# Attention over a paged cache, sample mixing and a feed-forward layer on one core: the opening's index search and rotations rewritten, two groups of attention held at once, turns of the identity added

### Which function is being tuned?

```
# 0: attention over a paged cache (8 heads, 4 K/V heads, 32 features each)
q, k, v = x @ Wq.T, x @ Wk.T, x @ Wv.T              # by head
q, k = rope(rms(q) , pos), rope(rms(k), pos)        # pos = length of the sample + token
k_blocks[blk, :, off, :], v_blocks[blk, :, off, :] = k, v     # blk from the sample's block table
x = x + softmax(mask(q @ k_all.T / 16)) @ v_all @ Wo.T        # the last 128 positions only
# 1: each sample's tokens mixed by its condition's 32 x 32 weights
x = x + einsum('bct,bcd->bdt', x, w1[condition])
# 2: the same by its subject's weights, and a bias
x = x + einsum('bct,bcd->bdt', x, w2[subject]) + bias[..., None]
# 3: gated feed-forward layer, 256 -> 1024 -> 256, with the subject's adapters of rank 16
h = silu(x @ Wg + x @ Ag[subject] @ Bg[subject]) * (x @ Wu + x @ Au[subject] @ Bu[subject])
x = x + h @ Wd + h @ Ad[subject] @ Bd[subject]
```

### What does the change do?

The opening is written anew. Lengths are spread to the partitions by small matrix products instead of many small loads. Nine block slots for each sample are loaded instead of twelve, 72 blocks a tile. The last writers of all tiles are found in one search: products of 0/1 matrices (`later_same`, `alive`, `same`) leave, for every sample and slot, the writing row, in PSUM; one chain of shifts and one set of place products then makes the indices of all groups, so that `window_rows` and the trips through DRAM go. There are two buffers of rows in DRAM instead of four. K and Q are rotated straight out of PSUM into a cosine and a sine part. For Q these two are added on TensorE, by products with the identity that also turn them (`turn_q`), and the rms factor is no longer multiplied into Q but into the scale of the exponentials (`qscale`). The mixing matrices are placed as diagonal blocks by SP's DMAs, and the two of each sample are multiplied into one group at a time (`turn_first`).

Pair 0's attention has second copies of its buffers, so that its two groups overlap. Weights are split in eleven smaller pieces, and Wd is loaded in two halves behind the second mixing product. Turns of the identity stand at five places on TensorE: 12 ahead of the place products (L1305), 16 ahead of pair 0's keys (L1334), and 4, 18 and 18 in `START_ORDER` (L1542). The 16 ahead of LoRA go.

In the diff below `bank` is PSUM, `k` a table of constants with the identity in it, and "..." marks what is left out.

```diff
+OLD = 9
+SLOTS = 11
...
+    [("mask", 0), ("kt", 0), ("warm", 4, 7, 0), ("scores", 0), ("mask", 1), ("warm", 18, 7, 0), ("kt", 1), ("den", 0), ("first", 0), ("high", "a"), ("high", "g0"),
...
-    [("warm", 16, 2), ("use", "a"), "lora", "adapt", ("use", "gu0"), ("use", "b"), "gate0", ("winner", 2),
...
+SPLITS = ("a", "g0", "b0", "u0", "b1", "g1", "u1", "d0", "d1", "ad", "bd")
...
-            window_rows(0)
+            def mix_blocks():
+
+                sp.wait_ge(mix_out, 32)
+                for n, block in enumerate((first_bd, second_bd)):
+                    for s in range(GB):
+                        sp.dma_start(block[s * T:(s + 1) * T, :, s * T:(s + 1) * T],
+                                     mix_rows[n, :, :].rearrange("(g s) (c d) -> s c g d", s=GB, d=T)[s]
+                                     ).then_inc(mix_back, 16)
+
...
+            gate_up("g0", Wg, 0, lower)
             for a, src in enumerate((Bg, Bu)):
-                sp.dma_start(b_raw[:, a * FF:(a + 1) * FF], src.rearrange("n r f -> (n r) f")).then_inc(w_in["b"], 16)
-            window_rows(1)
-            gate_up(1)
...
+            sp.wait_ge(mixer_psum, 2)
+            for half in range(2):
+                sp.dma_start(d_raw[:, half * half_d:(half + 1) * half_d].rearrange("p (k d) -> p k d", k=NF // 2),
+                             Wd[half * FF // 2:(half + 1) * FF // 2, :].rearrange("(k p) f -> p k f", p=P)
+                             ).then_inc(w_in[f"d{half}"], 16)
...
-            window_rows(2)
-            scatter_rows(2)
-            window_rows(3)
-            scatter_rows(3)
+            for t in range(2, NT):
+                for r in R:
+                    sp.wait_ge(kv_in[r], 16 * (GB + 1) * (t - 1))
+                scatter_rows(t)
...
+            find_blocks(0)
+            pool.wait_ge(wtidx_ready, 1)
+            pool.indirect_dma_start(
+                wblk_i[:, :], None, table.rearrange("b (n o) -> (b n) o", o=1),
+                bass.IndirectOffsetOnAxis(ap=wtidx[:, :], axis=0)).then_inc(wblk_in, 16)
+            pool.wait_ge(blk_in[0], 16)
             load_blocks(0)
-            pool.wait_ge(mix_idx_in, 32)
...
             for r in R:
                 prepare(r, r)
+            load_blocks(1)
...
+            def square_q(i):
+
                 act.wait_ge(q_psum, i + 1)
-                act.copy(q_in_f[:, 2 * i:2 * i + 2, :].rearrange("p t c -> p (t c)"), bank[Q_BANKS[i]][:, :]
-                         ).then_inc(q_ready, 1)
+                act.wait_ge(ssum_ready, i + 1)
+                act.activation(sq[i % 2][:, :], bank[Q_BANKS[i]][:, :], ACT.Square).then_inc(sq_ready, 1)
...
+            dve.wait_ge(wrow_psum, 1)
+            dve.scalar_tensor_tensor(later_same[:, :], wblk_rows, wblk_f[:, 0:1], c9("later"), ALU.is_equal, ALU.mult
+                                     ).then_inc(later_ready, 1)
...
-            def find_winners(t):
-
-                then(dve.tensor_scalar(same[:, :], wid_all[:, :], blk_f[:, t:t + 1], None, ALU.is_equal))
-                then(dve.tensor_tensor(cand[:, :, :], wr_all[:, :, :], over(same[:, :], 1, BLOCK), ALU.mult))
-                then(dve.tensor_reduce(winner[:, :], cand[:, :, :], AX.X, ALU.max))
...
+            dve.wait_ge(rows_psum, 1)
+            won, own = small("rows", B), c3("own")
+            then(dve.scalar_tensor_tensor(moved_by[:, :], won, float(TILE_ROWS - 1), own, ALU.add, ALU.subtract))
+            then(dve.scalar_tensor_tensor(moved_by[:, :], won, 0.0, moved_by[:, :], ALU.is_gt, ALU.mult))
+            then(dve.tensor_tensor(rows[:, :], moved_by[:, :], own, ALU.add))
+            width = WIDTH
+            for k in (3, 2, 1, 0):
+                width -= 1 << k
+                last = dve.copy_predicated(rows[:, 0:width], over(bits[:, k], 1, width), rows[:, 1 << k:width + (1 << k)])
+                if k:
+                    then(last)
+            last.then_inc(shift_ready, 1)
...
+            def q_rotate(i):
+                dve.wait_ge(q_psum, NPAIR)
+                groups = slice(2 * i, 2 * i + 2)
+                products(by_head(q_sin[:, groups, :], H), by_head(q_cos[:, groups, :], H),
+                         by_head(bank[Q_BANKS[i]][:, :].rearrange("p (t c) -> p t c", t=2), H), 1, groups, H
+                         ).then_inc(q_used, 1)
...
+            dve.wait_ge(rms_ready, 3)
+            q_at = slice(NG * G, NG * (G + H))
+            then(dve.reciprocal(rstd[:, q_at], rms[:, q_at]))
+            q_rstd = rstd[:, q_at].rearrange("p (n h c e) -> p n h c e", h=GS, c=2, e=2)
+            for c in range(2):
+                for h in range(GS):
+                    last = dve.tensor_tensor(q_spread[:, h, :, :, :, c].rearrange("p e n s -> p n s e"),
+                                             over(q_rstd[:, :, h, c, :], 2, GB),
+                                             over(over(c1("sample"), 1, NG), 3, 2), ALU.mult)
+            last.then_inc(spread_ready, 1)
...
-                        dve.tensor_scalar(ntop[r][:, q], top[r][:, q], -SCALE, None, ALU.mult).then_inc(ntop_ready, 1)
+                        dve.scalar_tensor_tensor(ntop[r][:, q], top[r][:, q], -1.0, qscale[:, n, q], ALU.mult, ALU.mult
+                                                 ).then_inc(ntop_ready, 1)
...
+            def turn_q(i):
+
+                if i == 0:
+                    pe.wait_ge(k_used, 4)
+                pe.wait_ge(q_used, i + 1)
+                for n in range(2):
+                    for h in range(GS):
+                        dst = bank[QT_BANKS[i]][:, n * GS * P:(n + 1) * GS * P].rearrange(
+                            "p (s h t) -> p h s t", s=GB, h=GS)[:, h, :, :]
+                        for k, part in enumerate((q_cos, q_sin)):
+                            last = pe.matmul(dst, part[:, 2 * i + n, h * KH:(h + 1) * KH], ident, start=(k == 0),
+                                             stop=(k == 1))
+                last.then_inc(qt_psum, 1)
...
+            pe.wait_ge(same_ready, 1)
+            for j in range(SLOTS):
+                at = SMALL["rows"][1] + j * BLOCK
+                last = pe.matmul(bank[0][0:B, at:at + BLOCK], same[:, j, :, :].rearrange("w t b -> w (t b)"), alive[:, :],
                                  start=True, stop=True)
...
+            pe.wait_ge(k_used, 4)
+            for n in range(12):
+                pe.transpose(bank[4][:, 0:P], ident, ident)
+            pe.wait_ge(shift_ready, 1)
+            at = SMALL["place"][1]
+            pe.transpose(bank[0][:, at:at + B], rows[:, 0:P], ident[0:B, 0:B])
+            for s in range(GB):
+                last = pe.matmul(bank[0][s * T:(s + 1) * T, at + B:at + B + NG], rows[:, P:SPAN],
+                                 c3("group")[:, s * NG:(s + 1) * NG], start=True, stop=True, tile_position=(0, s * T))
+            last.then_inc(place_psum, 1)
...
+            pe.wait_ge(w_ready, 3)
+            for n in range(16):
+                pe.transpose(bank[7][:, 0:P], ident, ident)
...
+            def turn_first(half):
+
+                if half == 0:
+                    pe.wait_ge(mix_back, 2 * GB * 16)
+                    pe.wait_ge(top_ready, 2)
+                else:
+                    pe.wait_ge(x1_ready, 1)
...
+                        pe.wait_ge(w_ready, 3)
+                        if step[3]:
+                            pe.wait_ge(top_ready, step[3])
```

1014 lines of the change are left out of this document (511 added, 503 removed), and 10 rows, old and new, of the table FIRST_ORDER.

### Where does the old version spend its time?

How to read it: one execution, slowest core, us unless ns; L and a number is a source line. 1 busy time by engine, 2 the same in 40 slices (tenths; PEclk the granted TensorE clock), 3 DMA queues, 4 the chain that set the end, 5 groups by cost and what they waited for, 6 DMA issues and landing times.

```text
span 282.6 us, 5090 instructions
## 1 busy us (share of the span) xinstructions
PE 215.8 (76%) x1973; PEld 195.9 (69%) x1973; DVE 164.3 (58%) x492; ACT 107.7 (38%) x306; POOL 85.0 (30%) x93
## 2 busy tenths in 40 slices
PE   1679611875173886487599998999998999989996
PEld 1568510864162576386588888898988898979995
DVE  0498988854655379767638248448338546335432
ACT  0556504066337441541317126247126246122320
POOL 0462011672407783311714333324243003000000
PEclk9999965555577799758879999999999999999999
DMA  5747899996898992890398940120030000010001
GB/s 120 181 103 167 132 194 263 169 371 231 129 223 196 162 242 70 123 236 4 93 222 133 242 133 1 34 64 0 19 116 1 2 0 2 2 38 0 2 0 37
DMA packets 77969, 31.52 MB, mean 112 GB/s; under 512 B 69577, under 2 KB 74441, under 8 KB 77129
## 3 DMA queue, kind: packets, MB, share of 16 engines
q1 hardware_dynamic: 71456, 18.80, 31.0%
q0 software_dynamic: 3072, 11.81, 16.1%
q10 hardware_dynamic: 3416, 0.59, 1.3%
HBM read 22.51 MB, written 11.80 MB: 121 GB/s over the span
## 4 chain that ended last, share of the span: by engine, by line
PE 42%; DVE 24%; ACT 9%; DMA 7%; SPq 6%; issue 5%; POOL 5%; ACTq 1%; DVEq 0%; POOLq 0%
PE bank L1362 29%; DVE prob L1045 5%; SPq L507 4%; ACT prob L767 4%; PE bank L1311 3%; DMA len_b<-in_lens 3%; PE bank L1348 2%; POOL prob L627 2%; DMA near<-rows_of,near_i 2%; DVE row_b L968 2%; DMA rows_of<-far_probs 2%; SPq L499 2%; POOL far L613 2%; DVE gu_low L1143 2%; PE bank L1287 1%
## 5 line engine op out<-in xcount | busy, mean ns | idle before, releaser
L613 POOL DMA_INDIRECT far<-rows_of,far_i x32 | 36.8, 1149 | 37.5 <-PE bank L1335 14.4
L1362 PE MATMUL bank<-xf_high,gu_high 128*128 128x256 f32 x128 | 40.4, 316 | 0.0
L627 POOL TENSOR_TENSOR prob<-prob,rden 128x512 f32<-128x512 f32 x16 | 16.8, 1048 | 78.6 <-DVE rden L1056 78.6
L1362 PE MATMUL bank<-xf_high,gu_low 128*128 128x256 f32 x128 | 37.7, 295 | 0.0
L1362 PE MATMUL bank<-xf_low,gu_high 128*128 128x256 f32 x128 | 37.6, 294 | 0.0
L767 ACT ACTIVATE prob<-prob,ntop 128x160 f32<-128x160 f32 x64 | 26.5, 415 | 17.9 <-DVE ntop L1051 17.9
L1080 DVE SCALAR_TENSOR_TENSOR gs<-th,bank 128x256 f32<-128x256 f32 x32 | 13.4, 420 | 32.7 <-ACT th L802 32.3
L1362 PEld LDWEIGHTS bank<-xf_high,gu_high 128*128 128x128 f32 x128 | 25.8, 202 | 1.4 <-issue 0.9
L1362 PEld LDWEIGHTS bank<-xf_low,gu_high 128*128 128x128 f32 x128 | 25.9, 203 | 0.2
L1362 PEld LDWEIGHTS bank<-xf_high,gu_low 128*128 128x128 f32 x128 | 25.8, 201 | 0.0
L802 ACT ACTIVATE th<-bank 128x256 f32<-128x256 f32 x32 | 11.9, 379 | 33.3 <-PE bank L1362 33.3
(11 more groups left out here) (201 smaller groups left out, 560.0 us busy)
## 6 DMA issues: line engine op xcount, KB each, us to landing
rows_of<-early SPq DMA_DIRECT2D x32, 192.0 KB, 4.8
xs<-in_x SPq DMA_DIRECT2D x2, 512.0 KB, 7.3
rows_of<-far_probs SPq DMA_DIRECT2D x2, 512.0 KB, 7.3
gu_raw<-in_Wg SPq DMA_DIRECT2D x2, 512.0 KB, 6.9
gu_raw<-in_Wu SPq DMA_DIRECT2D x2, 512.0 KB, 7.3
d_raw<-in_Wd SPq DMA_DIRECT2D x1, 1024.0 KB, 9.4
out<-xs SPq DMA_DIRECT2D x8, 128.0 KB, 1.8
far<-rows_of,far_i POOLq DMA_INDIRECT x32, 2.9
```

The lines of the kernel that those rows point to most:

```text
L613: pool.indirect_dma_start(far[r][:, s, :], None, rows_of[t], bass.IndirectOffsetOnAxis(ap=far_i[:, GB * n + s:GB * n + s + 1], axis=0)).th ...
L627: pool.tensor_tensor(v, v, over(scale, 2, P), ALU.mult).then_inc(prob_ready, 1)
L1362: last = pe.matmul(dst, w[a], x[b], start=start and n == 0, stop=stop and n == 2)
```

### How fast was the old version?

| | |
|---|---|
| device time, three runs | 284.97 us median (284.14 to 288.67) |
| the profiled execution | 284.45 us, its span 282.6 us |
| mean granted TensorE clock | 0.879 of full speed |
| busy | PE 215.8, DVE 164.3, ACT 107.7, POOL 85.0 us |

### What did the forecast say?

Bound: the chain of waits, movable only in the first 165.46 us. Keys at 56, attention 26 and first feed-forward pair 57 reach 139; with the rest unchanged the span is 256.1, plus 1.85 makes 258 us, range 247 to 275.

### What happened to the run time?

Run time went down by 7.1%.

The changed kernel takes **264.10 us** (median of 4 runs, 262.81 to 265.24) against 284.56 us for the kernel before on the same chip (283.81 to 288.67): a ratio of **0.929, 95% interval 0.922 to 0.935**. The forecast was 258, with a range of 247 to 275. The profiled execution took 263.52 us, its span is 261.7.

The account below looks back on a forecast made before the run.

Parts of the forecast that it names:

- Q's bursts paced by DVE: Sign of being right, in the opening: Q's products come in four bursts of 1.9 us between 43 and 54.
- a gather that lands at 53 to 57: Sign of being right, in the opening: the first gather lands then, within 2 us of the first key turn.
- the probabilities of group 3 behind a gather: Sign of being wrong, in the first feed-forward pair: POOL's probabilities of group 3 stand behind a gather.
- Rows, gather and places: Opening: K blocks load at about 13, places ready at 40.4, gather in at 54.6, pair 0's keys turn at 56.
- the start of the V/K products: Opening, behind some thirty DVE steps from 9.7 on: estimated at 16.8 us.
- Q: Opening: four parts of 16 instructions, 1.9 us a part, 7.6 in all, with DVE setting the pace.
- the rival at 3.6 us a part: Opening: turning Q costs 3.6 us a part, keys turn at 61, sum 263; chance 0.04.
- Pair 0's attention: From the first key turn to LoRA: a chain of ACT's with both groups held at once, 26 us against 37.0.
- First feed-forward pair: From the first LoRA to the second pair's: 57 us against 64.1, both index waits gone.
- the late loads: Rival, first feed-forward pair: group 3's probabilities wait on POOL behind group 4's gather; 10 us gives 268; chance 0.15.
- Loop and what follows: From the second pair's LoRA to the end: order kept, a loop pair still takes 42.9 us.
- The rival that TensorE would stay at 1.2 GHz up to LoRA: Half clock from the places to LoRA: keys at 63, attention 31, first pair 59, giving 272; chance 0.14.

Follow-up runs that it names:

- e4: The changed kernel with a constant scale in the exponentials instead of a column of factors, Q's rms factor left out of the computation: 259.7 us, ratio 0.903.
- e8: The changed kernel with SP sending the third scatter ahead of Ad and Bd instead of behind them: 257.9 us, ratio 0.899.
- e10: The changed kernel with the third scatter ahead of Ad and Bd and the half splits of g1 and u1 later: 254.1 us, ratio 0.888.
- e7: The changed kernel with pair 0's attention taking one group at a time again, second buffers, splits and identity turns kept: 264.3 us, ratio 0.922.
- e9: The kernel before the change with one of tile 1's four shifts, the other three left out of the computation: ratio 0.997 to the kernel before.
- e1: The changed kernel without any of the 68 identity turns: 262.6 us, ratio 0.917.
- e12: e10 without the 12 identity turns ahead of the places and the 16 ahead of pair 0's keys, the 40 in the attention kept: 255.0 us, ratio 0.889.
- e11: e10 without any of the 68 identity turns: 256.5 us, ratio 0.896.
- e3: The changed kernel with the half splits of g1 and u1 moved behind the turned probabilities of group 2: 262.8 us, ratio 0.917.
- e2: The changed kernel with group 4's gather and tile 3's block loads issued behind group 3's probabilities on POOL: 258.2 us, ratio 0.898.

### Why was the prediction right, and where its steps were off?

The time lies within the range and moved the way that was said. That it lies so near the 258 is in part luck: the keys came 4.6 us early, the four later stages together 10.2 late. Of the signs that were named, LoRA's start (79.1) and the two bursts of exponentials 7.1 us apart came. Q's bursts paced by DVE, a gather that lands at 53 to 57, a next pair of 55 to 59 and a loop of 42.9 did not, and one sign of being wrong came, the probabilities of group 3 behind a gather. By its steps:

**Rows, gather and places: right in kind, the places early by 2.4 us, the keys by 4.6.** K blocks load at 11.59 (13 was said), the places are ready at 37.97 (40.4), the keys turn at 51.4 (56). One microsecond of the rest is the one that was added for whichever end is late. The term that was off most is the start of the V/K products, the one estimate without a row: 13.37, not 16.8. What then bounds the places is a wait that the prediction did not name: TensorE stands for the table lookups of tiles 1 to 3, which now go behind the block loads (24.23 in the chain).

**Q: the size right, the pace wrong.** An instruction took 0.118 us at full clock, between the 0.112 and 0.119 of the prediction, and a part 1.9. So the rival at 3.6 us a part fell, and with it the sum by the Trainium skill's page "TensorE: Matmul & The Clock Gate", section Terms, by which an fp32 product would cost four times a turn: the 16 identity turns took 1.91 us, 0.119 each, and a product of two instructions 0.236. The gap ahead of the first part was 2.26 us (2.6 was said), the clock fell behind it, and the first part took 3.64. DVE did not pace the parts: after that slow one there was no gap left between them.

**Pair 0's attention: 27.8 for 26.** The chain is ACT's, as said, but two terms were off. The exponentials were mis-sized: 4.15 us a burst, since their scale is now read from a column, which costs the stage 0.6 us at equal clock (e4 against e8 and e10). Some 1.4 us are the stretch at half clock, which the sum did not have, and which e8 and e10 did not have either. The prediction left open what the gain of 9.3 us comes from. Holding two groups at once gives some 2 (e7), the shift's absence some 1.4 (e9), the turns 1.6 to 2.1 at the clock of 0.94 that the changed kernel had (e1; e12 against e11). The rest, some four, was not taken apart: reciprocals that POOL gets by halves, the half splits, and the full clock that TensorE brings along from Q's products are candidates, and none of them was tried alone.

**First feed-forward pair: the step that failed, 63.3 for 57.** The forecast gave the late loads a chance of 0.15 and left them out of its sum. They came: POOL's probabilities of group 3 stood behind a gather that waited for the third scatter, itself behind Ad, by the mechanism and at the place that the rival gave. They were 4.6 us late, not 10, and the clock fell to 0.5 behind the wait, which the rival did not charge. The sum from LoRA to the first turned probabilities was off too, 21.3 for 19.5 (its own terms, 17.6 and 0.95 and 1.15, make 19.7), with 0.75 of it in the longer burst. Both waits in one pair hid one another: shortening the first alone gave nothing (e3), removing the second alone 3.4 to 3.9 us (e2, e8), both together 7 (e10).

**Loop and what follows: said unchanged, 0.9 us a pair longer, and 1.2 from the third LoRA to the end.** This term was missing altogether: the scale of the exponentials again (e4: 42.8, and 74.3 to the end).

**The clock.** The rival that TensorE would stay at 1.2 GHz up to LoRA fell, as did the one behind it. The Trainium skill's page "TensorE: Matmul & The Clock Gate", section "Part 4: PE-mode transpose", says that matmuls in transpose mode do not count as busy for the clock. If the turns here are in that mode, which the trace does not name, the runs decide against the page: with 40 turns in its waits the stage showed 0.94 and 1.00 (e12, e10), without them 0.77 (e11). But the runs also say that at the time of the change the turns bought nothing that the time shows (0.917 with and without), since a wait for a transfer stood behind them.

### What carries over to other kernels?

When a change makes one stage earlier, walk each transfer queue that the next stage needs, in order, and ask which entry was hidden by the old lateness: here one large load ahead of a scatter on SP's queue gave back about a fifth of the gain (0.917 against 0.899 without it). A wait that ends at a time set by a transfer swallows whatever is saved ahead of it, so that an experiment ahead of such a wait shows nothing; remove the later wait first, or read the stage's own window beside the time. And an edit that moves work from one instruction into another's operand (here a product into the scale of an exponential) has a price at every instruction that takes the operand, in stages that the diff does not touch. Compare a stage between two runs at the same granted clock: here a stretch of 3 us at half clock, which came and went in unchanged code, was as large as the effects that were looked for.
